# Loop order of a decoder layer: the queries' low half two maxima earlier, one stack and three small copies earlier in SyncE's queue

## The chip, the cores and the metric

The kernel runs on one core of one Trainium2 chip. The metric is the device time of one execution in microseconds. The core has four compute engines that are used here (TensorE or PE, VectorE or DVE, ScalarE or ACT, GpSimd or POOL) and SyncE (SP), whose queue issues every copy (DMA) of this kernel. Each engine works through its own list of instructions in order, and the engines meet only through semaphores.

## The reference

One decoder layer over 16 items (batch 16, 256 tokens, width 256, all float32), with a context of 256 tokens of width 128 for each item. What is computed for each item:

```
h  = layernorm(x);   s = (h Wq)(h Wk)^T / 16;  x1 = x + softmax(s, axis=1) (h Wv)
h2 = layernorm(x1);  16 heads of width 16 over ctx, softmax, Wo, biases;  x2 = x1 + that
h3 = layernorm(x2);  r = sigmoid(mix_r(h3) Wr^T);  k = relu(mix_k(h3) Wk^T)^2;  out = x2 + r * (k Wv^T)
```

`mix` blends every token with the one before it. In the first part the softmax, and the sum with the values, run over the score matrix's first token index; the second part is ordinary cross attention with 16 heads.

## The kernel before, in words

The float32 products are made from a high and a low half of each operand (three matmuls, `mm3`), so most results of PE leave PSUM twice: ACT copies the high half, DVE subtracts to get the low half. For the queries these are `q_hi` (`high_biased`, L761) and `q_lo` (`low_biased`, L1130), two instructions each.

The 16 items are pipelined. Every engine has an order written out by hand, a list of pieces: `FILL` for the first items, `ORDER` for the loop over steps 8 to 15 (four turns of two steps), `DRAIN` for the rest. In `ORDER` a piece `name@age` works in step s on item s - age. Only `ORDER` is touched here, so the change stands in 8 of the program's steps.

One step of the loop, around the change:

- **PE** makes 16 products `max0` to `max15` (L988) for the row maxima of the cross attention, into two banks in turn. In between stand the stages of other items: `h2T`, then `qT` (the queries) between `max13` and `max14`, and after `max15` the `turn` (L973), which transposes the maxima. Then come `hT`, `value`, `ctxT`, `gT`, and `head0` to `head12` (L1000, the scores), with `proj` behind `head5`, `max0` of the next item behind `head7` and `weigh0`, and `h3T` behind `head9` and `weigh1`.
- **DVE** takes each product's maxima with `max_take` (L1167). Before the change its order runs `max_take12` to `max_take15`, `rec1` (reciprocals of the second half of the softmax sums, L1175), `turn_take` (L1164), `q_lo`, `hT_lo`.
- **SP** issues the copies in its own order. `k_stack0/1` and `q_stack0/1` are three copies each (L485) that spread the keys and queries over the rows of the tiles `KX` and `QX`; `max0` waits for all of them. `rows` (L516) brings the turned maxima into `QX`; `head0` waits for it. `q_zero` (L494) clears two rows of `QX`, and waits until all heads of the item two before are scored. `res_late` (L511) moves the residual with its bias to the buffer that the projection's sum reads. The softmax sums go through DRAM: `o_write` (L525), `den_read` (L533), then `rec` on DVE, `rec_write` (L551, 8 KB) and `rec_read` (L558, which waits for `rec_write`'s landing); `val_read` (L544) fetches the values.
- **POOL** multiplies values and reciprocals (`divide0`, `divide1`, L664), with `last_sum` between the two; ACT makes the high half (`cat_hi`), POOL the low half (`cat_lo0`, `cat_lo1`, L668), and `proj` on PE waits for both low halves.

A piece of SP waits where it stands, and everything behind it in the queue waits with it:

```python
sp.wait_ge(emptied(name, b), ready)          # stack: q_lo (or k_lo) is done
sp.wait_ge(rec_written[t], there)            # read_reciprocals: rec_write has landed
```

Of the kernel before, what the change touches and what calls it, by code (L numbers as in the profile page):

```python
# [149 lines left out]

ORDER = {
    "sync": """
        load_c@1 o_write0@4 load_x@0 den_read0@4 val_read0@4 o_write1@4 k_stack1@2 rec_write0@4 den_read1@4
        k_stack0@2 rec_write1@4 rec_read0@4 val_read1@4 rows@3 q_zero@2 rec_read1@4 res_late@3 q_stack0@2
        q_stack1@2 store@5""",
    "gpsimd": """
        step@5 mix_lo0@5 mix_lo1@5 rstd2@2 act_sq@5 act_lo@5 divide0@4 last_sum@5 divide1@4 cat_lo0@4 cat_lo1@4
# [10 lines left out]
        head9@2 weigh1@2 h3T@3 head10@2 max2@1 max3@1 head11@2 vx@0 max4@1 head12@2""",  # L168
    "vector": """
        max_take7@3 max_take8@3 apply2@2 max_take9@3 rec0@4 max_take10@3 max_take11@3 h2T_lo@2 apply1@1  # L170
        max_take12@3 max_take13@3 max_take14@3 max_take15@3 rec1@4 turn_take@3 q_lo@2 hT_lo@1 gated@5 ctxT_lo@1
        stats1@0 gT_lo@1 moments1@0 self_max@1 projected@4 stats3@4 moments3@4 k_lo@1 apply3@4 max_take0@2
        max_take1@2 self_rec@1 pT_lo@1 max_take2@2 max_take3@2 mix0@4 max_take4@2 mix1@4 attended@1 max_take5@2
        stats2@1 max_take6@2 moments2@1""",
# [1103 lines left out]
```

## Time and profile before

| what | value |
|---|---|
| time, median of 3 runs | 624.35 us (620.94 to 627.41) |
| the profiled execution's own time | 622.13 us |
| its span | 620.3 us |
| PE busy | 539.3 us, 87% |
| DVE busy | 434.6 us, 70% |
| ACT busy | 337.7 us, 54% |
| POOL busy | 276.0 us, 44% |
| DMA queue q1 | 48.3% of 16 engines' span |

The span is the profiled execution from its first to its last instruction; 1.8 us of its time lie around it. PE is the busiest engine, and its busy time is modelled, so 87% is no proof that it sets the end. A step of the loop is read best as a whole: the eight steps repeat each other, and one of them, 316.7 to 350.5 us, is the one whose rows stand below.

### The profile page before, as it was taken

How to read it: one execution, taken by the hardware profiler on the slowest of the kernel's cores; microseconds unless marked ns; L12 is line 12 of the kernel's file. 1: busy time of each engine (PE TensorE's matmuls, PEld its weight loads, DVE VectorE, ACT ScalarE, POOL GpSimd, SP SyncE). 2: the span in 40 equal slices, each digit the busy share in tenths (PEclk: the TensorE clock that was granted, in tenths of full speed). 3: DMA queues.
4: the chain of work that ended last, by engine and by line, in shares of the span. 5: the costliest groups of instructions: out<-in, count | busy, mean ns of one | idle time of the engine just before them, and what ended most of it. 6: DMA issues, size and time to landing. Idle time of an engine off the chain costs nothing.

```text
span 620.3 us, 13545 instructions
## 1 busy us (share of the span) xinstructions
PE 539.3 (87%) x4327; PEld 445.5 (72%) x4327; DVE 434.6 (70%) x923; ACT 337.7 (54%) x684; POOL 276.0 (44%) x320
## 2 busy tenths in 40 slices
PE   7498997989899798989888979889898989798996
PEld 6385766777778577776867768677777686676785
DVE  4178594968877596969697896969696979563320
ACT  3251555657484556666574838465665657454511
POOL 5036113345454446354553535364635553525353
PEclk9699999999999899999999999999999999989999
DMA  5546536462737456462636455565637453612300
GB/s 121 102 90 111 75 87 113 98 118 73 144 61 166 65 113 122 97 132 82 124 71 138 77 115 118 95 120 104 128 85 124 114 97 88 114 36 64 97 26 18
DMA packets 74473, 60.88 MB, mean 98 GB/s; under 512 B 16032, under 2 KB 72384, under 8 KB 74432
## 3 DMA queue, kind: packets, MB, share of 16 engines
q1 hardware_dynamic: 74432, 60.36, 48.3%
q8 instruction: 23, 0.38, 0.3%
q14 instruction: 18, 0.15, 0.1%
HBM read 17.57 MB, written 12.85 MB: 49 GB/s over the span
## 4 chain that ended last, share of the span: by engine, by line
PE 38%; DMA 18%; DVE 17%; SPq 12%; issue 8%; POOL 3%; ACT 3%; DVEq 0%; POOLq 0%; ACTq 0%
PE work L883 9%; PE tailb L883 8%; PE score L1000 6%; DVE mx L1167 6%; DMA hden<-o_dram 5%; PE outb L1015 5%; PE max L988 5%; SPq L485 4%; DMA QX<-QS 3%; DMA QX<-mxT 3%; DVE act L1193 3%; DMA OR<-r_dram 2%; DMA cin<-in_ctx 2%; DMA o_dram<-OU 2%; PE work L891 2%
## 5 line engine op out<-in xcount | busy, mean ns | idle before, releaser
L1167 DVE TENSOR_REDUCE mx<-max 128x2 f32<-128x512 f32 x256 | 166.8, 681 | 13.7 <-PE max L988 11.4
L782 ACT ACTIVATE E<-score 128x512 f32<-128x512 f32 x256 | 144.9, 597 | 44.9 <-PE score L1000 41.4
L988 PE MATMUL max<-KX,QX 128*128 128x512 f32 x256 | 104.5, 442 | 17.9 <-DVE mx L1167 8.8
L1000 PE MATMUL score<-QX,KX 128*128 128x256 f32 x512 | 97.7, 295 | 19.4 <-DMA QX<-mxT 11.2
L1000 PEld LDWEIGHTS score<-QX,KX 128*128 128x128 f32 x512 | 78.0, 191 | 34.1 <-ACT E L782 14.8
L988 PEld LDWEIGHTS max<-KX,QX 128*128 128x128 f32 x256 | 45.6, 189 | 47.7 <-DVE mx L1167 31.8
L1015 PE MATMUL outb<-E,VX 128*32 128x256 f32 x1024 | 67.7, 391 | 0.0
L664 POOL TENSOR_TENSOR OD<-OD,OR 128x256 f32<-128x256 f32 x32 | 23.4, 732 | 73.4 <-DMA OR<-r_dram 48.2
L1015 PEld LDWEIGHTS outb<-E,VX 128*32 128x32 f32 x1024 | 28.0, 111 | 23.5 <-issue 5.9
L685 POOL TENSOR_TENSOR step<-act 128x512 f32<-128x512 f32 x16 | 16.6, 1040 | 63.2 <-ACT act L814 63.2
L1115 DVE SCALAR_TENSOR_TENSOR h<-x,mv,rs 128x256 f32<-128x256 f32 x64 | 39.3, 654 | 5.0 <-POOL rs L633 4.9
L1137 DVE TENSOR_REDUCE nmax<-work 128x2 f32<-128x512 f32 x15 | 10.4, 691 | 42.1 <-PE work L883 42.1
L638 POOL TENSOR_TENSOR V<-v_full,V 128x512 fp32r<-128x512 f32 x16 | 20.5, 1284 | 35.3 <-ACT V L768 35.3
L673 POOL TENSOR_TENSOR step<-h3T 128x512 f32<-128x512 f32 x16 | 16.6, 1041 | 43.7 <-ACT h3T L800 43.7
L678 POOL TENSOR_TENSOR XR<-mixr,XR 128x512 fp32r<-128x512 f32 x16 | 21.4, 1340 | 30.8 <-ACT XR L805 30.8
L633 POOL TENSOR_TENSOR rs<-ve,half 128x2 f32<-128x2 f32 x48 | 33.3, 695 | 3.8
L1182 DVE TENSOR_TENSOR x<-tailb,x1b_late 128x512 f32<-128x512 f32 x16 | 11.1, 692 | 33.6 <-PE tailb L883 33.6
L631 POOL TENSOR_TENSOR ve<-mv,eps 128x2 f32<-128x2 f32 x48 | 9.3, 195 | 51.2 <-DVE mv L1108 51.1
L883 PE MATMUL tailb<-w_wo,catT 128*128 128x256 f32 x192 | 28.0, 299 | 1.9 <-POOL catT L668 1.9
L678 POOL TENSOR_TENSOR XK<-act,XK 128x512 fp32r<-128x512 f32 x16 | 20.5, 1281 | 19.7 <-ACT XK L805 19.7
L883 PE MATMUL tailb<-w_wvf,KA 128*128 128x256 f32 x192 | 26.6, 288 | 2.4 <-POOL KA L690 2.4
L789 ACT ACTIVATE OU<-outb 128x512 f32<-128x512 f32 x32 | 19.2, 599 | 16.5 <-PE outb L1015 16.5
(159 smaller groups left out, 1184.4 us busy)
## 6 DMA issues: line engine op xcount, KB each, us to landing
KX<-KS SPq DMA_DIRECT2D x96, 128.0 KB, 4.1
QX<-QS SPq DMA_DIRECT2D x96, 128.0 KB, 4.6
o_dram<-OU SPq DMA_DIRECT2D x32, 256.0 KB, 2.1
xin<-in_x SPq DMA_DIRECT2D x16, 256.0 KB, 2.8
x1b_late<-x1b SPq DMA_DIRECT2D x16, 256.0 KB, 3.3
OD<-o_dram SPq DMA_DIRECT2D x32, 128.0 KB
OR<-r_dram SPq DMA_DIRECT2D x32, 128.0 KB
out<-ff SPq DMA_DIRECT2D x16, 256.0 KB, 4.1
```

What stands on the lines that cost most here:

```text
L485: sp.dma_start(dst[row:row + DK, heads, :].bitcast(F32), parts[:, par, part, :].bitcast(F32)).then_inc(done, 16)
L633: pool.tensor_tensor(ln["rs"][:, :], ln["ve"][:, :], half[:, :], ALU.pow).then_inc(ln["s_rs"], 1)
L638: pool.tensor_tensor(parts[:, 1, :, :], full[:, :, :], parts[:, 0, :, :].bitcast(F32), ALU.subtract).then_inc(done, 1)
L664: pool.tensor_tensor(OD[:, t, :], OD[:, t, :], OR[:, t, :], ALU.mult).then_inc(cat_ready[t], 1)
L678: pool.tensor_tensor(parts[:, 1, :, :], full[:, :, :], parts[:, 0, :, :].bitcast(F32), ALU.subtract).then_inc(mix_lo[n], 1)
L782: act_e.activation(E[:, h % PB, :], scoreb[h % 2][:, :], ACT.Exp, scale=HEAD_SCALE).then_inc(exp_done, 1)
L883: ins = pe.matmul(dst, lhs[:, a, k, cols_l], rhs[:, b, k, cols_r], start=(k == 0 and i == 0), stop=(k == tiles - 1 and i == 2))
L988: ins = pe.matmul(max_bank(name)[:, :], QX[n][:, i, tile(t)], KX[n][:, i:H:HB, :], start=True, stop=True)
L1000: ins = pe.matmul(scoreb[h % 2][:, T * t:T * (t + 1)], KX[n][:, h, tile(t)], QX[n][:, h % HB, :], start=True, stop=True)
L1015: ins = pe.matmul(outb[VW * j:VW * (j + 1), T * (g % 2):T * (g % 2 + 1)], VX[n][:, t, h, :], E[:, h % PB, T * t:T * (t + 1)], start=(t == ...
L1115: ins = dve.scalar_tensor_tensor(out=ln["h"][:, t, :], in0=src[:, t, :], scalar=ln["mv"][:, t, 0:1], in1=ln["rs"][:, t:t + 1].to_broadcast ...
L1167: dve.tensor_reduce(mx[:, t, i:H:HB], max_bank(name)[:, :].rearrange("p (h k) -> p h k", h=2), AX.X, ALU.max).then_inc(max_taken, 1)
```

## The change

It reorders two lists of the loop. In DVE's list `q_lo@2` moves from behind `turn_take@3` to between `max_take13@3` and `max_take14@3`. In SP's list `res_late@3` and `q_zero@2` move up to behind `o_write0@4`, in front of `load_x@0`; `q_stack0@2` moves up to behind `k_stack0@2`, in front of `rec_write1@4`; and `rows@3` moves in front of `rec_read0@4` and `val_read1@4`. No piece is added or taken away, and no instruction inside a piece differs.

```diff
 ORDER = {
     "sync": """
-        load_c@1 o_write0@4 load_x@0 den_read0@4 val_read0@4 o_write1@4 k_stack1@2 rec_write0@4 den_read1@4
-        k_stack0@2 rec_write1@4 rec_read0@4 val_read1@4 rows@3 q_zero@2 rec_read1@4 res_late@3 q_stack0@2
+        load_c@1 o_write0@4 res_late@3 q_zero@2 load_x@0 den_read0@4 val_read0@4 o_write1@4 k_stack1@2
+        rec_write0@4 den_read1@4 k_stack0@2 q_stack0@2 rec_write1@4 rows@3 rec_read0@4 val_read1@4 rec_read1@4
         q_stack1@2 store@5""",
...
     "vector": """
         max_take7@3 max_take8@3 apply2@2 max_take9@3 rec0@4 max_take10@3 max_take11@3 h2T_lo@2 apply1@1
-        max_take12@3 max_take13@3 max_take14@3 max_take15@3 rec1@4 turn_take@3 q_lo@2 hT_lo@1 gated@5 ctxT_lo@1
+        max_take12@3 max_take13@3 q_lo@2 max_take14@3 max_take15@3 rec1@4 turn_take@3 hT_lo@1 gated@5 ctxT_lo@1
```

## Rows read from the trace of the kernel before

**Rows 1.** Windows, one loop step: engines' busy us (count), granted clock, DMA share, GB/s.

```profile
316.70:350.50 33.80, 29.96 (x254) 25.03 (x253) 27.74 (x58) 20.66 (x44) 16.49 (x19) 1.00 0.54 107
```

**Rows 2.** Waits of PE, whole span: us in total, times, longest us.

```profile
PE score L1000 <- DMA QX<-mxT: 11.2, 9, 1.7
...
PE max L988 <- DMA QX<-QS: 4.9, 6, 1.0
```

**Rows 3.** Chain that ended last: start us, us, what.

```profile
341.95 4.94 DMA QX<-QS
```

**Rows 4.** Timeline of PE: start us, us, line, tile, count, idle before and releaser.

```profile
320.68 0.64 PE L1000 MATMUL score<-QX,KX 128*128 128x256 f32 x4
...
333.01 0.39 PE L973 MATMUL max<-ident,mx 128*16 128x128 f32 x2 [1.07 <-DVE mx L1167]
...
338.01 0.74 PE L1000 MATMUL score<-QX,KX 128*128 128x256 f32 x4 [0.96 <-DMA QX<-mxT]
...
342.39 1.68 PE L883 MATMUL tailb<-w_wo,catT 128*128 128x256 f32 x12
...
347.22 0.50 PE L988 MATMUL max<-KX,QX 128*128 128x512 f32 x1 [0.98 <-DMA QX<-QS]
...
349.79 0.66 PE L891 MATMUL tailb<-ident,h 128*128 128x128 f32 x4
```

**Rows 5.** Timeline of DVE, same columns.

```profile
330.10 1.29 DVE L1167 TENSOR_REDUCE mx<-max 128x2 f32<-128x512 f32 x2
331.67 1.29 DVE L1167 TENSOR_REDUCE mx<-max 128x2 f32<-128x512 f32 x2 [0.27 <-PE max L988]
...
333.78 0.85 DVE L1130 SCALAR_TENSOR_TENSOR QS<-work,bq_c,QS 128x256 fp32r<-128x256 f32 x2
...
347.04 1.88 DVE L1115 SCALAR_TENSOR_TENSOR h<-x,mv,rs 128x256 f32<-128x256 f32 x2 [0.25 <-POOL rs L633]
```

**Rows 6.** Timeline of ACT, same columns.

```profile
331.43 0.84 ACT L761 ACTIVATE QS<-work,bq_c 128x256 fp32r<-128x256 f32 x2 [0.64 <-PE work L883]
```

**Rows 7.** Timeline of SP's queue: start us, us of issuing, line, copy, count.

```profile
316.74 0.36 SPq L525 DMA_DIRECT2D o_dram<-OU  x1
322.69 0.38 SPq L439 DMA_DIRECT2D xin<-in_x  x1
...
329.31 1.86 SPq L485 DMA_DIRECT2D KX<-KS  x3
333.40 0.34 SPq L551 DMA_DIRECT2D r_dram<-hrec  x1
...
335.55 0.57 SPq L516 DMA_DIRECT2D QX<-mxT  x1
...
336.96 0.63 SPq L558 DMA_DIRECT2D OR<-r_dram  x1
```

**Rows 8.** Timeline of POOL, same columns as PE's.

```profile
336.79 0.72 POOL L664 TENSOR_TENSOR OD<-OD,OR 128x256 f32<-128x256 f32 x1 [4.19 <-DMA OR<-r_dram]
...
340.11 0.73 POOL L664 TENSOR_TENSOR OD<-OD,OR 128x256 f32<-128x256 f32 x1 [1.36 <-issue]
340.81 1.44 POOL L668 TENSOR_TENSOR catT<-OD,catT 128x256 fp32r<-128x256 f32 x2
```

**Rows 9.** DMA issues, window around 333.4: copy, KB, us from issue to landing.

```profile
r_dram<-hrec SPq DMA_DIRECT2D x1, 8.0 KB, 1.9
```

**Rows 10.** DMA issues, window around 327.85, behind three copies to KX.

```profile
r_dram<-hrec SPq DMA_DIRECT2D x1, 8.0 KB, 4.7
```

**Rows 11.** DMA issues, window around 125.12, behind three copies to KX.

```profile
r_dram<-hrec SPq DMA_DIRECT2D x1, 8.0 KB, 3.5
```

**Rows 12.** DMA issues, window around 163.4, the third of three.

```profile
KX<-KS SPq DMA_DIRECT2D x1, 128.0 KB, 3.9
```

**Rows 13.** Timeline of PE at the loop's first step.

```profile
206.12 0.50 PE L1000 MATMUL score<-QX,KX 128*128 128x256 f32 x2 [3.67 <-ACT E L782]
```

**Rows 14.** Windows, a stretch after it, columns of rows 1.

```profile
208.00:210.00 2.00, 2.00 (x18) 1.32 (x21) 0.77 (x2) 0.66 (x3) 0.56 (x1) 0.50 0.38 131
```

## The prediction

> **What bounds the kernel now.** I read the windows by loop step first, then PE's waits, then the chain of waits, then each engine's timeline over one step. A step takes 33.8 us, PE works in 29.96 of them, and the granted clock is 1.00 [rows 1]: the time that can move is PE's 3.8 us of standing. In the step that I follow they are 1.07 us before the turn of the maxima, 0.96 before `head0` (the copy `rows`), 0.98 before `max0` (the queries' stacks) and smaller waits for DVE [rows 4]. Over the span PE waits 11.2 us for `rows` and 4.9 for the stacks [rows 2]. The chain passes through the stacks' landing, 4.94 us after the last is issued [rows 3], and before that through SP's queue, which hardly rests from 322.69 on. Its two pauses are what the change aims at: 316.74 to 322.69, and from 331.17 (329.31 + 1.86, the end of `k_stack0`) to 333.40, where it stands for `rec1` [rows 7].
>
> A second path is as tight and doesn't show in a list of waits: rec_write1, rec_read1, `divide1`, `cat_lo1`, `proj`. The low halves end at 340.81 + 1.44 = 342.25 and `proj` starts at 342.39 [rows 4, 8]. It has 0.14 us of slack.
>
> **The change, step by step.** All times are those of this step, and each new one is an estimate from its rows.
>
> **res_late and q_zero earlier.** With its register work such a copy takes SP about 0.7 us (335.55 to 336.96 is 1.41 for `rows` and `q_zero`) [rows 7]. Issued behind 316.74, both would be gone by 318.2, but `q_zero` waits for the heads of the item two before, which PE ends at 320.68 + 0.64 = 321.32 [rows 4]. It is out by about 322.0. Behind it stand `load_x` and the copies of the sums; `load_x` was issued only at 322.69, after its own wait [rows 7]. Cost nothing, cover 0.6 us; if the heads came later than that, every copy behind would move by the excess. The gain is 1.4 us less queue between rec_write1 and the last stack.
>
> **q_lo earlier.** DVE is free behind `max_take13` at 330.10 + 1.29 = 331.39 [rows 5], but `q_hi` ends on ACT only at 331.43 + 0.84 = 332.27 [rows 6]. DVE now stands 0.9 us, works 0.85 [rows 5] until about 333.15, and takes maxima 14 and 15 in 1.29 until 334.45 instead of 332.96. Queued behind that wait on DVE are those two, `rec1`, `turn_take` and `hT_lo`; PE waits for the second of them. The turn moves from 333.01 to 334.5, **+1.5 us**, and with it all that PE has up to `gT`: that ended at 338.01 - 0.96 = 337.05 and now ends at 338.5. So PE's wait for `rows` is eaten up, and half a microsecond more.
>
> **q_stack0 earlier.** It waits for `q_lo`, so SP issues it from 333.2 to 335.1 (1.86 for three, [rows 7]). Behind it stand rec_write1, `rows`, both reads and q_stack1. rec_write1 goes at 335.2 instead of 333.40, `rows` at about 335.8 instead of 335.55. `rec_read0` and `val_read1`, now behind `rows`, take 0.8 each, so rec_read1 can't be issued before 338.1; it was 336.96. That is +1.1 before any landing is counted. `rec_read0` goes out at 336.5 instead of right behind rec_write1 (about 333.9), 2.6 later, which moves `divide0` from 336.79 to 339.4; between that start and `divide1` POOL has 340.11 - 336.79 - 1.36 = 1.96 us of work [rows 8], so it does not hold `divide1` before 341.4.
>
> **The landing of rec_write1** is the unknown. Alone it took 1.9 us [rows 9]; directly behind three stacks 4.7, with `val_read0` and `o_write1` just ahead of those [rows 10], and 3.5 where the three had found a quieter queue [rows 11]. Here it is directly behind three stacks. The queue is quiet ahead of them, since `k_stack0` was issued two microseconds earlier, so I take 3.5; the ends 1.9 and 4.7 stay for the range. It lands at 338.7 (337.1 to 339.9), and rec_read1 goes at 338.85 (338.1 to 340.05). `divide1` started 3.15 us after that issue and the low halves ended 2.14 later [rows 7, 8]. New end: 344.15 (343.4 to 345.35); `proj` at 344.3 instead of 342.39, **+1.9 us (+1.15 to +3.1)**.
>
> By the Trainium skill (DMA: Bandwidth & Descriptors, Queues, rings and completion order) each DMA engine takes descriptors in ring order, which speaks against putting 384 KB in front of a small copy that is waited for; rows 10 against rows 9 agree. The same page's split of one DMA into some 2.0 us and its bytes at 436 GB/s (Anatomy of one DMA) would give 8 KB an estimated 2.0 us wherever it stands, so `proj` at +1.15 to +1.2.
>
> **rows.** A third stack of a quiet queue landed after 3.9 us [rows 12], here at about 338.4; `rows` is issued 0.2 later than before and needed 2.46 to `head0` (335.55 to 338.01), so 338.3, or up to 4.7 after 335.8 if it is held like rows 10. I take 338.9 for `head0`, +0.9. It is covered: `proj` is later than that anyway.
>
> **What comes back.** Behind rec_read1 only q_stack1 is left, out by about 341.6; even with 4.94 [rows 3] for the last of them it lands before 346. PE would reach `max0` at 347.22 - 0.98 + 1.9 = 348.1, so the 0.98 wait goes. Not all of it counts: `h3T` stood at 349.79, but its input on DVE, which follows from `proj`, ended at 347.04 + 1.88 = 348.92 [rows 4, 5] and moves with `proj`. Only 349.79 - 348.92 = 0.87 comes back. From there the tail's mixing, the take of `out` and DVE's run of maxima follow one another, and SP's `load_x` waits for that run: a step longer is longer for every engine.
>
> **Sum.** +1.9 - 0.87 = about +1.05 us a step, with the bounds +0.28 and +2.25. The loop has 8 steps: +8.4 (2.2 to 18). The profiled execution took 622.13, so **630.5** (624.4 to 640.1). The median of the runs, 624.35, lies 2.2 above that execution, 0.4%; on its footing everything is that much later.
>
> **Rivals.**
>
> *Reciprocals not held (22%).* rec_write1 lands after its 1.9 us, the lower bound throughout: 8 times 0.28, **624.4**. For it: the queue has been quiet for two microseconds when the first stack is issued, and rows 9. Against it: rows 10 and 11, both behind three stacks, both slow. The 2.0 us that the Trainium skill gives for a small copy (DMA: Bandwidth & Descriptors, Anatomy of one DMA) would lead here too.
>
> *The stacks alone set the step (12%, faster).* If the chain's last link, SP's queue to the landing before `max0`, is what the whole cycle hangs on, then the 0.98 us wait goes and nothing else moves: 8 times 0.98, 7.8 us less, **614.3**. For it: the chain runs through that landing [rows 3], and PE's wait there is real [rows 4]. It decides if `proj` keeps its place, which needs rec_read1 no later than 336.96 + 0.14, or other slack behind `proj` than I found. Against it: +1.5 at the turn is forced by `q_hi`, and 0.14 us is all the projection has.
>
> *The clock falls (8%, slower still).* PE now stands from 331.94 (333.01 - 1.07) to 334.5, 2.56 us. At 1.07 the clock stayed at its higher level, 1.00 [rows 1, 4]; after a stand of 3.67 us [rows 13] it went to 0.50, which is 1.2 GHz, for 2 us at least [rows 14]. Two microseconds at half speed cost 1.0 more a step: 8 times 2.05, **638.5**. My stand lies between the two; I give it little, since a stand of 1.07 in every step left no mark on the clock.
>
> **Numbers.** Forecast 58%, at 630.5, its own range 624.4 to 640.1. One per cent, about what can be told from no change, is 6.2 us. Of the forecast's 58, 10 fall under that, at the lower bounds, and 48 over it. Slower: 48 + 8 = 56%. Same: 22 + 10 = 32%. Faster: 12%. The range takes in the rival at 624.4 and the clock's 638.5 and leaves out the faster one: 621 to 642.
>
> **What would show it.** In the new trace: PE's idle before the turn near 2.5 us, with DVE idle before `q_lo` by 0.9 on ACT's `QS`; rec_write1's landing near 3.5, and SP standing some 0.8 us between `val_read1` and rec_read1 for it; `proj` waiting for POOL's low halves, or for `exp` behind `cat_hi1` on ACT; no wait before `max0`; steps of about 34.9 us between `o_write0` and the next. Wrong would be: steps of 33.8 or less, `proj` without a wait, or rec_read1 issued straight behind `val_read1`. A granted clock under 1.00 inside the loop would speak for the third rival.

## The result, and the profile after

The change makes the kernel slower: 645.69 us (642.9 to 647.94) against 623.67, a ratio of **1.0359** (95% interval 1.0319 to 1.04). The profiled execution took 647.94 us with a span of 646.2, 25.8 more than the one of before. The direction was forecast; the forecast size, 8.4 us, is a third of that. A ratio here and below compares executions in the chip's fast state alone; the few in its slow state, at a lower clock or over 1.5% above the fastest of the same kernel, are left out of it.

From the page of the changed kernel, its span, the shares of PE and DVE, and the chain that ended last by line:

```profile
span 646.2 us, 13545 instructions
...
PE 554.2 (86%) x4327; PEld 458.3 (71%) x4327; DVE 433.0 (67%) x923; ACT 339.2 (52%) x684; POOL 276.1 (43%) x320
...
PE tailb L883 11%; PE work L883 9%; PE max L988 7%; DVE mx L1167 6%; DMA OR<-r_dram 5%; PE score L1000 5%; DMA r_dram<-hrec 5%; PE outb L1015 4%; SPq L485 3%; DVE act L1193 2%; DVE st L1099 2%; DMA cin<-in_ctx 2%; DVE h L1115 2%; DMA hden<-o_dram 1%; PE tailb L891 1%
```

The count of instructions is the same. The chain now runs through the two copies of the reciprocals (`r_dram<-hrec`, `OR<-r_dram`, 10% together). Before, `OR<-r_dram` had 2% of it, and the queries' stacks [rows 3] and `rows` had 3% each. PE's waits (us in total, times, longest) say the same:

```profile
PE max L973 <- DVE mx L1167: 23.1, 11, 2.5
PE score L1000 <- ACT E L782: 18.9, 16, 3.5
...
PE score L1000 <- DMA QX<-mxT: 4.1, 5, 1.5
```

`rows` fell from 11.2 to 4.1 [rows 2], and the wait before `max0` for the stacks is no longer in the list. What grew are the waits before the turn (from 11.7 to 23.1) and of the scores for ACT's exponentials (from 7.9 to 18.9).

One step of the changed kernel answers to rows 4 to 9. `max_take13` ends in it at 379.36, against 331.39 before, so 47.97 is to be taken off to compare. SP's queue (start, us of issuing):

```profile
369.19 0.62 SPq L494 DMA_DIRECT2D QX<-KX  x1
370.67 0.39 SPq L439 DMA_DIRECT2D xin<-in_x  x1
...
377.11 1.86 SPq L485 DMA_DIRECT2D KX<-KS  x3
381.19 1.84 SPq L485 DMA_DIRECT2D QX<-QS  x3
383.20 0.46 SPq L551 DMA_DIRECT2D r_dram<-hrec  x1
383.86 0.58 SPq L516 DMA_DIRECT2D QX<-mxT  x1
384.62 0.66 SPq L558 DMA_DIRECT2D OR<-r_dram  x1
385.47 0.59 SPq L544 DMA_DIRECT2D OD<-o_dram  x1
386.74 0.57 SPq L558 DMA_DIRECT2D OR<-r_dram  x1
387.48 1.91 SPq L485 DMA_DIRECT2D QX<-QS  x3
```

DVE, PE, POOL and ACT in the same step (start, us, idle before and releaser):

```profile
380.28 0.88 DVE L1130 SCALAR_TENSOR_TENSOR QS<-work,bq_c,QS 128x256 fp32r<-128x256 f32 x2 [0.92 <-ACT QS L761]
```

```profile
382.41 0.39 PE L973 MATMUL max<-ident,mx 128*16 128x128 f32 x2 [2.50 <-DVE mx L1167]
...
386.96 0.73 PE L1000 MATMUL score<-QX,KX 128*128 128x256 f32 x4 [0.54 <-DMA QX<-mxT]
...
392.83 0.50 PE L1000 MATMUL score<-QX,KX 128*128 128x256 f32 x2 [1.60 <-ACT E L782]
393.36 1.86 PE L883 MATMUL tailb<-w_wo,catT 128*128 128x256 f32 x12
...
398.63 0.50 PE L988 MATMUL max<-KX,QX 128*128 128x512 f32 x1
```

```profile
391.12 0.72 POOL L664 TENSOR_TENSOR OD<-OD,OR 128x256 f32<-128x256 f32 x1 [1.47 <-issue]
391.80 1.41 POOL L668 TENSOR_TENSOR catT<-OD,catT 128x256 fp32r<-128x256 f32 x2
```

```profile
391.88 0.42 ACT L796 ACTIVATE catT<-OD 128x256 fp32r<-128x256 f32 x1 [1.91 <-POOL OD L664]
392.20 0.58 ACT L782 ACTIVATE E<-score 128x512 f32<-128x512 f32 x1
```

Up to rec_read1 it goes as forecast. From there on it doesn't: `divide1` starts 4.38 us behind rec_read1's issue (386.74 to 391.12), where it was 3.15 [rows 7, 8]. ACT stands 1.91 us for it, the exponential behind it is late, and PE stands 1.60 us before `head5`.

Over eight steps I read the same points off the timelines, counted from the start of the turn (means in us; "read" is rec_read1's issue to `divide1`, "out" the take of `out` on DVE, behind which `load_x` goes):

| kernel | rec_read1 issued | read, mean (min to max) | `proj` | `proj` to out | turn to out |
|---|---|---|---|---|---|
| before | 3.89 | 3.23 (3.05 to 3.55) | 9.64 | 12.87 | 22.51 |
| after | 4.47 | 4.81 (3.68 to 6.10) | 11.52 | 12.96 | 24.48 |

From turn to turn a step takes 37.18 us in the mean, against 33.98: 3.20 more, of which 1.97 lie between the turn and `out` and 1.23 between `out` and the next turn. Eight times that is 25.6 us, nearly all of the 25.9 by which the span grew.

The trace also holds the times at which rec_read1's semaphore rises, nine for each copy, the first about 1 us after the issue. In each of these steps `divide1` starts 0.12 us behind the ninth rise, and the last rise of `val_read1`, the other copy that `divide1` needs, is 1.8 us or more before that start. So it is rec_read1 that `divide1` waits for. Its second rise comes 2.53 us after the issue in the kernel before and 2.73 in the changed one, its last 3.11 and 4.69 (means): what grew is mainly the time between the two.

The clock fell as well. Windows of the changed kernel, 394 to 398 us (span of the window, busy us by engine, granted clock, DMA share, GB/s):

```profile
394.00:396.00 2.00, 2.00 (x14) 2.00 (x13) 0.58 (x1) 1.47 (x6) 1.92 (x4) 0.66 0.00 0
396.00:398.00 2.00, 2.00 (x15) 1.46 (x17) 1.28 (x6) 1.32 (x4) 1.20 (x3) 0.50 0.00 0
```

In all but one of the eight steps a stretch of this kind stands somewhere in the loop, where the kernel before had none. In five it begins within 1.1 us of the turn, in two around `proj`, as here.

### The profile page after: what moved, and what is told of

Same layout as the page of the kernel before. It is cut to its first block, busy times and chain, and to the rows that moved or that the text cites. A ratio compares the mean times of both kernels' runs of the same rounds, so it can differ in the third digit from the quotient of the medians.

```text
span 646.2 us, 13545 instructions
## 1 busy us (share of the span) xinstructions
PE 554.2 (86%) x4327; PEld 458.3 (71%) x4327; DVE 433.0 (67%) x923; ACT 339.2 (52%) x684; POOL 276.1 (43%) x320
## 4 chain that ended last, share of the span: by engine, by line
PE 40%; DVE 18%; DMA 16%; issue 11%; SPq 5%; POOL 5%; ACT 4%; DVEq 0%; POOLq 0%; ACTq 0%
PE tailb L883 11%; PE work L883 9%; PE max L988 7%; DVE mx L1167 6%; DMA OR<-r_dram 5%; PE score L1000 5%; DMA r_dram<-hrec 5%; PE outb L1015 4%; SPq L485 3%; DVE act L1193 2%; DVE st L1099 2%; DMA cin<-in_ctx 2%; DVE h L1115 2%; DMA hden<-o_dram 1%; PE tailb L891 1%
## 5 line engine op out<-in xcount | busy, mean ns | idle before, releaser
L1000 PE MATMUL score<-QX,KX 128*128 128x256 f32 x512 | 99.2, 295 | 23.2 <-ACT E L782 18.9
L988 PE MATMUL max<-KX,QX 128*128 128x512 f32 x256 | 107.6, 453 | 12.3 <-DVE mx L1167 8.5
L1182 DVE TENSOR_TENSOR x<-tailb,x1b_late 128x512 f32<-128x512 f32 x16 | 11.1, 692 | 50.2 <-PE tailb L883 50.2
L1015 PEld LDWEIGHTS outb<-E,VX 128*32 128x32 f32 x1024 | 27.7, 109 | 23.1 <-issue 5.2
L883 PE MATMUL tailb<-w_wvf,KA 128*128 128x256 f32 x192 | 31.5, 322 | 2.6 <-POOL KA L690 2.6
L1137 DVE TENSOR_REDUCE nmax<-work 128x2 f32<-128x512 f32 x15 | 10.4, 692 | 32.9 <-PE work L883 32.9
L883 PEld LDWEIGHTS tailb<-w_wvf,KA 128*128 128x128 f32 x192 | 28.6, 225 | 3.6 <-issue 3.6
L796 ACT ACTIVATE catT<-OD 128x256 fp32r<-128x256 f32 x32 | 13.4, 418 | 32.4 <-POOL OD L664 32.4
```

What stands on the lines that cost most here:

```text
L883: ins = pe.matmul(dst, lhs[:, a, k, cols_l], rhs[:, b, k, cols_r], start=(k == 0 and i == 0), stop=(k == tiles - 1 and i == 2))
L988: ins = pe.matmul(max_bank(name)[:, :], QX[n][:, i, tile(t)], KX[n][:, i:H:HB, :], start=True, stop=True)
L1000: ins = pe.matmul(scoreb[h % 2][:, T * t:T * (t + 1)], KX[n][:, h, tile(t)], QX[n][:, h % HB, :], start=True, stop=True)
L1015: ins = pe.matmul(outb[VW * j:VW * (j + 1), T * (g % 2):T * (g % 2 + 1)], VX[n][:, t, h, :], E[:, h % PB, T * t:T * (t + 1)], start=(t == ...
```

## The experiments

Two theories at the start. **Two causes**: the wait for the queries' high half (`q_hi`) and the reciprocals' write behind a stack both cost, as forecast, and the fallen clock makes up the rest. **One cause**: either VectorE's part or SyncE's part alone does it. All ratios are to the kernel before on the same chip, with their 95% intervals. The diffs show the part of a list that changes, with its line breaks left out; where matmuls are added, the few lines that let the loop issue them are not shown.

**1. VectorE's part alone.**

```diff
-max_take12@3 max_take13@3 max_take14@3 max_take15@3 rec1@4 turn_take@3 q_lo@2 hT_lo@1
+max_take12@3 max_take13@3 q_lo@2 max_take14@3 max_take15@3 rec1@4 turn_take@3 hT_lo@1
```

> Only VectorE's part of the change: the queries' low half in front of max_take14, SyncE's list as before. Two-cause theory (the wait for the queries' high half and the reciprocals' write behind a stack both cost): the turn comes 1.5 us later, and SyncE's copies behind the reciprocals with it (rec_write1 at +1.35 us, landing again after 1.9 us), so about +1.35 us a step without anything given back: 8 x 1.35 = 11 us more, about 634 to 635, granted clock 1.00 in the loop. Rival, SyncE's order alone is the cause: under 3 us more. Rival, the long stand before the turn alone makes the clock fall: as slow as the whole change, 640 or more, with stretches under 1.00 in most steps.

Measured: 628.27 us, ratio 1.0173 (1.0116 to 1.0229), 10.7 us. The price of the late turn came out near the 1.35 us a step that were worked out: the ratio gives 1.34 for each of eight steps, the profiled execution 1.11 from turn to turn (35.09 against 33.98). But the clock did fall here too, in seven of the eight steps, each time within 1.5 us of the turn:

```profile
370.42 0.59 PE L973 MATMUL max<-ident,mx 128*16 128x128 f32 x2 [2.49 <-DVE mx L1167]
```

```profile
369.00:371.00 2.00, 0.58 (x3) 0.49 (x4) 1.52 (x4) 0.00 (x0) 0.00 (x0) 0.72 0.13 12
371.00:373.00 2.00, 2.00 (x12) 2.00 (x11) 0.88 (x2) 0.60 (x1) 0.00 (x0) 0.50 0.18 51
```

It cost nothing that shows: turn to out is 22.37 in the mean, against 22.51 before. PE's slower work lies ahead of `head0`, where PE otherwise stood for `rows`, and that wait fell from 11.2 to 2.3 us over the span.

**2. SyncE's part alone.**

```diff
-k_stack0@2 rec_write1@4 rec_read0@4 val_read1@4 rows@3 q_zero@2 rec_read1@4 res_late@3 q_stack0@2 q_stack1@2
+k_stack0@2 q_stack0@2 rec_write1@4 rows@3 rec_read0@4 val_read1@4 rec_read1@4 q_stack1@2
```

(with `res_late` and `q_zero` in front of `load_x`, as in the change)

> Only SyncE's part: its list as after, VectorE's as before. The first stack now stands in front of rec_write1 but waits for a low half that comes only after the turn's take. Two-cause theory: rec_write1 goes out some 3.2 us later than before and lands after 3.5 us, the projection is 3.3 us late, 0.9 of it given back before max0: about +2.4 us a step, 19 us more, about 643; PE stands at head0 and head5, not at the turn. Rival, VectorE's wait alone is the cause: under 5 us more, or faster, since the small copies left the run.

Measured: 652.9 us, ratio 1.0555 (1.0496 to 1.0613), worse than the whole change and worse than I expected. Rec_read1 is issued 7.14 us behind the turn, as worked out (3.9 plus 3.3), but the read then takes 4.77 us and not 3.2. That is the same excess as in the changed kernel. The two parts don't add: with `q_lo` late, the first stack holds all copies behind it. Each part costs by itself, so one cause alone, in either form, is out.

**3. Only the two small copies moved up.**

```diff
-load_c@1 o_write0@4 load_x@0
+load_c@1 o_write0@4 res_late@3 q_zero@2 load_x@0
...
-rows@3 q_zero@2 rec_read1@4 res_late@3 q_stack0@2
+rows@3 rec_read1@4 q_stack0@2
```

> The kernel before with only the residual's move and the clearing copy of SyncE moved up in front of load_x; the stacks, rows and VectorE's list as before. Theory that the queue from the reciprocals to the last stack counts: rec_read1 goes out 0.7 us earlier and the stacks 1.5 us earlier, PE's wait of about 1 us before max0 goes, up to 0.87 us a step: 7 us less, about 617. Rival, VectorE's run sets the step and the stacks' landing is hidden: within 2 us of before.

Measured: 618.12 us, ratio 0.9994 (0.9959 to 1.0029). No gain, though rec_read1 is issued 0.65 us sooner (3.24) and the wait before `max0` is gone. The read took 4.40 us in the mean. This suggested a third theory: **a large stack issued right behind rec_read1 slows that read**. Before, `res_late` stands between the two; in the change, and here, it doesn't.

**4. The whole change, with unread matmuls ahead of the turn.**

```diff
-max14@2 max15@2 turn@2
+max14@2 max15@2 warm16@2 turn@2
```

> The whole change, with 16 matmuls whose result nobody reads put between max15 and the turn (about 2.1 us of the 2.5 us stand). It adds work and leaves every wait where it is. Theory that a part of the loss is the clock that falls to half for some 3.5 us in most steps: the loop's clock stays at 1.00 or nearly, and about 1.3 us a step comes back, 634 to 637. Rival, the clock falls because of the later stand before head5, or its fall is covered: still 643 to 648.

Measured: 643.0 us, ratio 1.0372 (1.0304 to 1.044). The clock fell in three steps instead of seven, and the ratio is that of the change. In steps in which the clock stayed up `proj` still comes 10.4 to 11.1 us behind the turn (9.64 before) and the take of `out` 22.8 to 23.8 (22.5 before), so the clock isn't what delays `proj`. The three falls that are left begin around `proj`, and there they do go with a loss: `proj` to out is 13.8 to 14.2 us in these steps and 12.1 to 12.9 in the others, and `max0` starts 5.2 to 5.3 us behind `proj` instead of 3.6 to 3.8.

**5. The residual's move back in its place.**

```diff
-load_c@1 o_write0@4 res_late@3 q_zero@2 load_x@0
+load_c@1 o_write0@4 q_zero@2 load_x@0
...
-rec_read1@4 q_stack1@2
+rec_read1@4 res_late@3 q_stack1@2
```

> The whole change but for one copy: the residual's move (res_late) stays between rec_read1 and the stack behind it, as before. Theory that a stack issued right behind rec_read1 slows that read (issue to divide1 4.4 us in the median of the changed kernel, 3.2 before): the time to divide1 returns to about 3.2, some 1.2 us a step, 10 us, come back: ratio to before 1.018 to 1.024. Rival, the read is slow because of the first stack ahead of it: still 4.4, ratio 1.033 to 1.038.

Measured: 633.41 us, ratio 1.0239 (1.0168 to 1.031). The read falls from 4.81 to 3.59. In one step, SP's queue and POOL:

```profile
414.93 0.57 SPq L558 DMA_DIRECT2D OR<-r_dram  x1
415.77 0.54 SPq L511 DMA_DIRECT2D x1b_late<-x1b  x1
416.48 1.91 SPq L485 DMA_DIRECT2D QX<-QS  x3
```

```profile
418.50 0.74 POOL L664 TENSOR_TENSOR OD<-OD,OR 128x256 f32<-128x256 f32 x1 [0.46 <-issue]
```

Putting one copy of 256 KB between the read and the stack, 1.55 us of queue instead of 0.74, brings a third of the loss back.

**6. Only the clearing copy moved up, from the kernel before.**

```diff
-load_c@1 o_write0@4 load_x@0
+load_c@1 o_write0@4 q_zero@2 load_x@0
...
-rows@3 q_zero@2 rec_read1@4 res_late@3 q_stack0@2
+rows@3 rec_read1@4 res_late@3 q_stack0@2
```

> The kernel before with only the clearing copy (q_zero) moved up in front of load_x; the residual's move stays between rec_read1 and the stacks. Stack-behind theory: rec_read1 goes out 0.7 us earlier and still takes 3.2, the projection and the stacks come 0.6 to 0.7 us earlier, 4 to 6 us less: ratio about 0.992. Rival, VectorE's run sets the step: ratio 0.998 to 1.002.

Measured: 616.94 us, ratio **0.9936** (0.9896 to 0.9977). The read is issued as early as in run 3 (3.20) and takes 3.45 us, not 4.40. This version beats both kernels, by 0.6% the one before; the interval leaves out 1. The mean of all twelve executions, 616.79 us, lies 0.4% under that of the kernel before. The profiled execution shows little of it: 33.82 us from turn to turn against 33.98.

**7. The same, and rows ahead of two reads.**

```diff
-k_stack0@2 rec_write1@4 rec_read0@4 val_read1@4 rows@3 q_zero@2 rec_read1@4
+k_stack0@2 rec_write1@4 rows@3 rec_read0@4 val_read1@4 rec_read1@4
```

> As the run with only the clearing copy moved up, and rows in front of rec_read0 and val_read1 besides. PE's wait for rows (about 1 us) goes too, but the projection waits for the low halves as there: ratio 0.988 to 0.993, and PE stands before head5 or proj instead of head0. If head0 is what the step hangs on, 0.985. Rival, VectorE's run sets the step: 0.998 to 1.002.

Measured: 626.22 us, ratio 1.0109 (1.0075 to 1.0142), on the other side of every expectation. `head0` comes at 3.96 behind the turn instead of 5.30 in run 6, but now the three reads follow one another without `rows` between them, the read takes 4.21, and the stacks behind take 5.0 to 7.1 us from the last issue to landing (4.2 to 5.8 in run 6). PE stands up to 2.2 us before `max0`, and behind the three longest of these stands (1.8 to 2.2) the clock falls; in a fourth step it falls around `proj`.

**8. Only the residual's move up.**

```diff
-load_c@1 o_write0@4 load_x@0
+load_c@1 o_write0@4 res_late@3 load_x@0
...
-rec_read1@4 res_late@3 q_stack0@2
+rec_read1@4 q_stack0@2
```

> The kernel before with only the residual's move (res_late) moved up in front of load_x; the clearing copy stays. The first stack now stands right behind rec_read1, which is issued where it was. Stack-behind theory: issue to divide1 goes from 3.2 to about 4.5 us, the projection is 1 us late, less what comes back before max0: ratio 1.003 to 1.010. Rival, what stands behind a read does not matter: the stacks come 0.8 us earlier, ratio 0.993 to 1.000.

Measured: 617.34 us, ratio 0.996 (0.9919 to 1.0). The read grows from 3.23 to 3.76, less than the 4.5 expected, and the time doesn't grow at all. The theory's direction holds here, its size and its price don't. In the profiled execution `proj` comes 0.36 us later, 0.19 come back before out, and a step is 0.17 longer (34.15), which the ratio doesn't show.

**9. Run 7 with unread matmuls ahead of max0.**

```diff
-head7@2 weigh0@2 max0@1
+head7@2 weigh0@2 warm10@1 max0@1
```

> The run with the clearing copy and rows moved up, plus 10 matmuls whose result nobody reads in front of max0 (about 1.3 us of PE work at full clock, in a bank that is free there), where PE stood up to 2.2 us for the stacks and the clock fell in the steps that came out longest. Theory that the fallen clock made that version slow: no or few stretches under 1.00 in the loop, max0 to the take of out back to its usual length, ratio 0.990 to 0.998. Rival, the stand itself or something else made it slow and the clock only follows: ratio 1.008 to 1.014.

Measured: 628.38 us, ratio 1.0116 (1.0036 to 1.0197). The clock now falls in two steps, not four, and the time is that of run 7. `proj` to out takes 14.7 us in these two and still 13.2 to 13.8 in the others, against 12.5 to 12.8 in run 6. So the clock isn't all that makes that version slow. How much of run 7's loss its falls are isn't shown: they stand in its four longest steps from `proj` to out (13.7 to 15.9), but three of these have its longest stands too, and what the unread matmuls cost themselves was not measured.

**10. The whole change with unread matmuls in both stands of PE.**

```diff
-max14@2 max15@2 turn@2
+max14@2 max15@2 warm16@2 turn@2
...
-head4@2 head5@2 proj@3
+head4@2 warmt10@3 head5@2 proj@3
```

> The whole change, with unread matmuls both before the turn (16) and before head5 (10, into the tail's bank, whose last content has been taken), the two longest stands of PE. It adds work and no wait that was not there. If the fallen clock makes up a small part of the loss (two of eight steps show it behind the projection): loop clock 0.99 or more, ratio 1.028 to 1.034. If its falls are hidden altogether: 1.034 to 1.038. If they are all that the forecast missed: 1.017 to 1.022.

Measured: 642.07 us, ratio 1.0331 (1.0275 to 1.0387). The loop's mean clock is 0.988 against 0.959 in the changed kernel. The ratio lies 0.3% under the change's, and the intervals overlap by most of their width: the fallen clock's part in the loss looks small, and whether it is 0.3% or nothing stays open. That it is all of what the forecast missed is out. Of the two falls that are left one stands around `proj`, and that step takes 13.65 us from `proj` to out, the others 12.1 to 12.9.

**11. The second stack behind the store.**

```diff
-rec_read1@4 q_stack1@2 store@5
+rec_read1@4 store@5 q_stack1@2
```

> The whole change with the second stack put behind the store of the result, so that SyncE stands for last_sum (some 7 us behind the turn) before it issues the stack. Nothing large is then issued behind rec_read1 for 2 us or more. Stack-behind theory: rec_read1 to divide1 falls to 3.0 to 3.3 us, 1.2 to 1.5 us a step come back less what the later stack costs before max0: ratio 1.016 to 1.024. Rival, the first stack ahead or the crowd of reads ahead slows it: still over 4, ratio 1.035 or more.

Measured: 630.57 us, ratio 1.0164 (1.0087 to 1.024). Two neighbours in SP's list change places and half of the loss is gone. SP now stands for the store's input before it issues the stack:

```profile
410.74 0.57 SPq L558 DMA_DIRECT2D OR<-r_dram  x1
413.83 0.41 SPq L564 DMA_DIRECT2D out<-ff  x1
414.43 1.90 SPq L485 DMA_DIRECT2D QX<-QS  x3
```

```profile
413.85 0.74 POOL L664 TENSOR_TENSOR OD<-OD,OR 128x256 f32<-128x256 f32 x1 [0.20 <-issue]
```

The read takes 3.11 us here and 3.10 in the mean (2.83 to 3.35), with the first stack, `rows` and both other reads ahead of it as in the change. So what stands ahead of it is not what slows it there; the stack behind is. The clock fell in five steps, and turn to out is 22.47, that of before.

**12. VectorE's part with the clearing copy moved up.**

> VectorE's part of the change together with only the clearing copy moved up; stacks, rows and the residual's move as before. If the parts add: the ratio of VectorE's part alone (1.017) less what the clearing copy gave alone (0.006): 1.009 to 1.013. If the clearing copy's gain came from the same slack that the later turn uses up: 1.017. What then separates the whole change with the residual's move put back (1.024) from this run is the first stack and rows moved up: 1.1 to 1.5%.

The edits are those of runs 1 and 6 together. Measured: 627.49 us, ratio 1.0108 (1.0072 to 1.0143): 1.0173 less the clearing copy's 0.0064 is 1.0109. These two add. Run 5 has the first stack and `rows` moved up besides, and is 1.3% slower than this run, 0.66 us a step. The read takes the same there (3.59, here 3.56), but it is issued 1.32 us later, and `proj` comes 0.64 later. So these two moves do cost by way of the later issue, as the forecast had it. Run 11 has them too, with a faster read, and is 0.6% slower than this run, 0.24 us a step; its interval overlaps with this one's.

The means over the eight steps, as in the table above:

| run | rec_read1 issued | read | `proj` | `proj` to out | turn to out | ratio |
|---|---|---|---|---|---|---|
| 1, VectorE alone | 3.70 | 3.04 | 9.44 | 12.93 | 22.37 | 1.0173 |
| 2, SyncE alone | 7.14 | 4.77 | 14.29 | 12.86 | 27.15 | 1.0555 |
| 3, small copies up | 3.24 | 4.40 | 9.97 | 12.70 | 22.68 | 0.9994 |
| 4, change, matmuls before the turn | 4.39 | 4.27 | 10.91 | 13.12 | 24.02 | 1.0372 |
| 5, residual between | 4.34 | 3.59 | 10.20 | 12.70 | 22.90 | 1.0239 |
| 6, clearing copy up | 3.20 | 3.45 | 9.64 | 12.72 | 22.36 | 0.9936 |
| 7, rows up too | 3.35 | 4.21 | 9.82 | 14.12 | 23.94 | 1.0109 |
| 8, residual up | 3.83 | 3.76 | 10.00 | 12.68 | 22.68 | 0.9960 |
| 9, run 7, matmuls before `max0` | 3.36 | 4.30 | 9.90 | 13.75 | 23.66 | 1.0116 |
| 10, change, matmuls in both stands | 4.47 | 4.49 | 11.22 | 12.79 | 24.01 | 1.0331 |
| 11, store between | 4.38 | 3.10 | 9.76 | 12.71 | 22.47 | 1.0164 |
| 12, VectorE, clearing copy | 3.02 | 3.56 | 9.55 | 12.69 | 22.24 | 1.0108 |

## Why the prediction was right in direction and wrong in size

Point by point, for the step shown (47.97 taken off).

- **The small copies.** `q_zero` went out at 321.2 and `load_x` at 322.70; forecast 321.4 to 322.0 and no delay. Right.
- **The turn, +1.5.** DVE stood 0.92 us for `q_hi`, PE 2.50 before the turn, which came at 334.44; forecast 334.5. Right for this step, and run 1 gives it alone, 1.7% of time. In the mean a step grew by 1.23 ahead of the turn, not by 1.5.
- **The write behind the stack.** rec_write1 was issued at 335.23, and the DMA view gives its landing:

```profile
r_dram<-hrec SPq DMA_DIRECT2D x1, 8.0 KB, 3.5
```

  That is the value I took between rows 9, 10 and 11. The Trainium skill (DMA: Bandwidth & Descriptors, Anatomy of one DMA) fits some 2.0 us and the bytes to copies that GpSimd issues; taken over to this one it gives an estimated 2.0 us, which agrees with the 1.9 of rows 9 and not with the 3.5 here, and the measurement decides. The ring order that the Trainium skill states (DMA: Bandwidth & Descriptors, Queues, rings and completion order) agrees with the 3.5. Rec_read1 went at 338.77, forecast 338.85, and `head0` at 338.99, forecast 338.9. Right.
- **`divide1` 3.15 us behind rec_read1: the first step that failed.** I took the latency of the read from a place where `res_late` and a small gap stand behind it, and carried it to a place where 384 KB of stack follow at once. It measured 4.38 in this step and 4.81 in the mean, so `proj` was late by 3.0 us here and not by 1.9. Run 11 shows the stack behind to be the cause, by making that one exchange; runs 5 and 3 against 6 agree, and run 8 in part. I had asked what stands ahead of a copy in the queue, never what stands behind it; and it is the end of the read's landing that came late, hardly its beginning. The Trainium skill (DMA: Bandwidth & Descriptors, Two DMAs through the same engine are not ordered) says that descriptors of one queue start in order but are pipelined; that a read issued first is slowed by what is issued after it fits this, and 3.10 against 4.81 is its size here.
- **"Only 0.87 comes back": the second step that failed.** I looked at `h3T`, which PE did late, and not at what uses it. DVE takes four maxima and `PT`'s low half before the mixing, and in the kernel before it hardly rests in that run:

```profile
350.96 1.29 DVE L1167 TENSOR_REDUCE mx<-max 128x2 f32<-128x512 f32 x2 [0.17 <-PE max L988]
```

  Where the wait before `max0` is gone and the clock stays up behind `proj` (runs 3, 5, 8, 11), `proj` to out is 12.68 to 12.71, against 12.87: about 0.17 us come back, as much as the idle of that row, and not 0.87. In the changed kernel it is 12.96, nothing at all: six steps have 12.68 in the mean, and the two in which the clock fell around `proj` have 13.53 and 14.08.
- **Sum.** With the measured means: 1.23 for the turn, 1.88 for `proj` behind it, 0.09 lost where I had 0.87 coming back, 3.20 us a step where I had 1.05. (The upper bound, 3.1 - 0.87, is 2.23 and not 2.25.) Of the 1.88, the later issue of rec_read1 is 0.58 and the longer read 1.58; 0.28 come back between `divide1` and `proj`. In ratios, about half of the loss is the turn (1.0173 alone) and about half the second stack right behind the read (1.0359 against 1.0164). The smaller parts go against each other: the clearing copy gives back 0.6% (run 6), and the first stack ahead of rec_write1 with `rows` behind it costs 0.6% in run 11 and 1.3% in run 5, both against run 12. That second cause is real, but not the largest.
- **The rivals.** That the reciprocals aren't held and that the stacks alone set the step are out. The clock did fall, in seven of eight steps, though I gave it 8 in 100, and my 1.0 us for each fall fits only where it stands around `proj`: those two steps are 0.66 and 1.21 us over the 12.87 of before. The falls at the turn, as in runs 1 and 11, have no visible cost. Runs 4 and 10 took most of the falls away; run 4 gained nothing and run 10 0.3%, less than the intervals tell apart. The stand of 3.67 us that I took for the loop's first step [rows 13] lies in the fill, ahead of the loop's first `o_write0` at 219.51.
- **What was to show it** held: the stand of 2.5, the landing of 3.5, SP's short stand before rec_read1, no wait before `max0`. The step length did not, 35.5 to 38.0 where I had 34.9.

What stays open: why the read in run 7 takes 4.21 us with `res_late` behind it (the three reads without a gap are the likely difference, and no run takes that apart), why run 8's slower read costs no time by its ratio, and what the falls of the clock cost in all.

## What to carry to other kernels

When a copy moves in an in-order queue, price the latency of its neighbours on both sides: here a read that the projection waited for did better with a pause behind it (3.10 us) or one copy (3.59) than with a stack right behind (4.81). A wait taken away gives back no more than the engine that consumes the result was idle for; follow it to that engine's own list before counting it. And moving the work that frees a stage ahead of the work that ends it is worth it only if its input is there: 0.9 us of waiting for ACT and 0.85 of work were added to the path that sets the step, to make a stack earlier that had hardly anybody waiting.

## What the runs showed of the hardware

- The landing of a small DMA write behind three 128 KB copies took 3.5 us as in the nearest row, but a 128 KB broadcast read from DRAM was slowed by copies issued *after* it, from 3.1 to 4.8 us in the mean and 6.1 at most (run 11 against the changed kernel). Its semaphore's second rise came nearly as early, 2.49 and 2.73 us after the issue; the last came after 2.98 and 4.69.
- The granted clock fell to its lower level, 0.50, around a single stand of PE of about 2.5 us before the turn, in seven of eight steps of run 1 and five of run 11; stands of about 1 us, three in a step, never did it in the loop of the kernel before. What a fall cost went by where it stood. At the turn it cost no time that shows (turn to out 22.37 and 22.47 us, against 22.51), as PE's slower work lay in front of a wait that was there anyway. Around `proj` it went with 13.5 to 14.2 us from `proj` to out in the changed kernel and runs 4 and 10, against 12.1 to 12.9 in their other steps.
